# Eight-core gated scan layer: an own order of work for the last three tiles, with half of the gate projection in the first quarter of the tile

## The chip, the cores and the metric

The kernel runs on the 8 cores of one Trainium2 chip, each with 16 of the 128 sequences; the cores don't talk to each other. The metric is the device time in microseconds of the slowest core; it is the median of the runs where there are several.

## What is computed

```python
xr, gate = jnp.split(x @ W_in.T, 2, axis=-1)
xr = xr + t_emb[:, None, :]
xc = silu(causal depthwise conv of 4 taps over the sequence (xr) + b_conv)
xn = (xc - mean) / jnp.sqrt(var + 1e-05) * ln_g + ln_b
Bm, Cm, dt = jnp.split(xn @ W_xproj.T, 3, axis=-1)
dt = jnp.tanh(dt @ W_dt.T + b_dt) * 0.01
Ad = 1.0 + dt * (-jnp.tanh(A_log))
Bd = Bm * jnp.minimum(jnp.linalg.norm(xn, axis=-1, keepdims=True), 1.0)
def step(h, inputs):
    ad, bd, xt, ct = inputs
    h = jnp.clip(h * ad[:, :, None] + bd[:, :, None] * xt[:, None, :], -10.0, 10.0)
    yt = jnp.einsum('bd,bdh->bh', ct, h)
    return (h, yt)
y = ys + D * xn
out = x + y * silu(gate) @ W_out.T
```

Batch and sequence are 128 each, the model width 512, the inner width 1024, the state 16, all in float32. On PE the gate and the output projections are done as three products of rounded halves (high x high, high x low, low x high), so that each float32 operand is split into a high part (a copy to fp32r) and a low part (a subtraction).

## The kernel before, in words

A core works through its 128 time steps in TILES = 16 tiles of TS = 8 steps. Two tiles share one chunk of input projection and convolution (CHUNKS = 8). The work is pipelined by hand: while tile T runs its scan, the engines prepare tile U = T + 1 (transposes, statistics, normalisation, coefficients) and finish tile V = T - 1 (gating, transposing, output projection). Chunk f of the input projection is made in the two tiles before it is needed; from tile 13 on there is none left (`conv` is false). Each engine runs one program, in order; the order is written out in the loop `for T in range(TILES)` of each block, and engines meet by semaphores.

On PE (`tensor` block) a tile is: eight `spread(T, m)`, m = 0 to 7 (line 453), which multiply coefficients into `px` for two updates each; four `contract(T, u)` (line 466), which sum the states into `py`; between them the work for U and V: `turn_xc` (394) and `project_parts`/`project_sum` (402, 409) for U, `turn_yg` (480) and `project_out` (493) for V, `turn_coefs` (432) and `turn_wd` (440) for U, and the gate projection of T itself, `gate(h, first, end, T)` (421), 12 matmuls for each half h. Before, `gate(0, ...)` stands behind spread 5 and `gate(1, ...)` behind spread 6 and 7. The matmuls that aren't scan work share two PSUM banks `wb[0]`, `wb[1]`; `bank_orders()` lists in which order each is used, and `vacant`, `filled` and `read_out` turn this list into semaphore values.

On DVE a tile is 16 `update(T, i)` (1044), two for each spread, each waiting for its spread; after them `read_y(V)` (1050, pair 0), `low_yg(V)` (1055, pair 1), `projections(U)` (949, 954), `expand(U)` (966, 969, pair 3), `decays(U)` (pair 4), `input_coefs(U)` (pair 5), `low_coefs(U)` (pair 6), `limits(U)` (pair 7). `contract(T, 0)` overwrites `py`, so it waits for both `low_yg(V)`.

On ACT a tile begins with `copy_xc(0, U)` and `copy_xc(1, U)` (637), `copy_xp` (643), `square_deviations` (652), then `copy_yg(V)` (696), `normalise(U)` (656), and only then `high_gate_x(T)` (665), which splits the gate projection's input, `square`/`high_part` (687, 691), `copy_out(V)` (671), `silu_gate` (677) and `copy_coefs` (714). On POOL it begins with `mean(U)` (826, 828), `apply_gate(V)` (881), `inverse_std` and `affine` (847, 849); `low_gate_x(T)` (842) stands behind `skip_term(U)` (855), ahead of `low_part(U)` (869), and `add_residual(V)` (874) follows.

SP issues all DMAs, in order: `load_residual(V)`; `load_gate(T)` (285, 256 KB), which waits until POOL has gated V's output, since its target `xg` is half of `sg`; `stack_first(U)`, 12 copies of xhi (296) and 12 of the low parts (302) behind `hi_done` and `lo_done`; `store(V)` (325) behind `out_added`; and `stack_last(U)`, 4 and 4 more copies that wait for the last spread of tile T.

Of the kernel before, what the change touches and what calls it, by code (L numbers as in the profile page):

```python
# [5 lines left out]
F32 = mybir.dt.float32  # L6
F32R = mybir.dt.float32r
BF16 = mybir.dt.bfloat16
ALU = mybir.AluOpType
# [26 lines left out]
PAIRS = ITEMS // 2  # L36
HROWS = P // 2
# [3 lines left out]
def bank_orders():  # L41
# [3 lines left out]
    for T in range(TILES + 1):  # L45
# [12 lines left out]
        if T < TILES:  # L58
            orders[0] += [("ga0", T), ("ga1", T)]
# [21 lines left out]
def build(nc, xT, xgate, xtok, temb, w_in, w_conv, b_conv, ln_g, ln_b, g_rows, b_rows, d_rows, w_x, w_x3,  # L81
          w_dt, b_dt, a_log, w_out, ident, mask, out):
    with ExitStack() as ctx:
# [62 lines left out]
        x3 = sg[:, 0:3 * P].rearrange("p (v x) -> p v x", v=3)  # L146
        zero = sb("zero", [P, TS])
# [99 lines left out]

        def apart(eng):

            eng.nop(nofuse=True)  # L250
# [26 lines left out]
        def _(sp):  # L277
# [5 lines left out]
            def load_gate(T):  # L283
                wait_above_zero(sp, yg_done, 2 * T)
                sp.dma_start(xg, xgate[T]).then_inc(xg_loaded, 16)
# [69 lines left out]
            for T in range(TILES):  # L355
# [3 lines left out]
                if T > 0:  # L359
                    load_gate(T)  # L360
# [6 lines left out]
                if U < TILES:  # L367
                    stack_last(U)
            load_residual(TILES - 1)
# [4 lines left out]
        def _(pe):  # L374
# [51 lines left out]
            def turn_coefs(U):  # L426
# [4 lines left out]
                for v in range(3):  # L431
                    mm = nc.tensor.transpose(ps[:, v * P:(v + 1) * P], x3[:, v, :], idn[:])
# [97 lines left out]
            for T in range(TILES):  # L530
# [54 lines left out]
                gate(1, 1, KD, T)  # L585
            contract(TILES - 1, NU - 1)
# [6 lines left out]
        def _(act):  # L593
# [69 lines left out]
            def high_gate_x(T):  # L663
                act.wait_ge(xg_loaded, 16 * (T + 1))
                nc.scalar.activation(xg_hi[:], xg, ACT.Copy).then_inc(xg_high, 1)
# [82 lines left out]
            for T in range(TILES):  # L748
# [47 lines left out]
                silu_gate(1, T)  # L796
            copy_yg(0, TILES - 1)
# [3 lines left out]
        def _(pool):  # L801
# [38 lines left out]
            def low_gate_x(T):  # L840
                pool.wait_ge(xg_high, T + 1)
                nc.gpsimd.tensor_tensor(xg_lo[:], xg, xg_hi[:].bitcast(F32), ALU.subtract).then_inc(xg_low, 1)
# [73 lines left out]
            for T in range(TILES):  # L916
# [23 lines left out]
                if conv:  # L940
                    convolve(q + 1, f)

        @block.vector
        def _(dve):
# [12 lines left out]
            def expand(U):  # L957

                dve.wait_ge(th_done, U + 1)
                dve.wait_ge(nrm_done, U + 1)  # L960
# [5 lines left out]
                nc.vector.scalar_tensor_tensor(x3[:, 0, :].rearrange("p (b d) -> p b d", b=NB), row_b, nrm[:], places, ALU.mult, ALU.mult)  # L966
                for v in (1, 2):
                    row = q48[:, v * DS:(v + 1) * DS].unsqueeze(1).to_broadcast([P, NB, DS])
                    ins = nc.vector.tensor_tensor(x3[:, v, :].rearrange("p (b d) -> p b d", b=NB), row, places, ALU.mult)  # L969
# [179 lines left out]
            for T in range(TILES):  # L1149
                U, V = T + 1, T - 1  # L1150
                prepare, finish = U < TILES, V >= 0
                for m in range(PAIRS):
# [17 lines left out]
                    if m == 5 and prepare:  # L1170
                        input_coefs(U)
# [74 lines left out]
```

## Time and profile before

| what | value |
|---|---|
| median of 2 runs | 656.4 us (656.23 to 656.57) |
| the profiled execution | 657.47 us, span of its slowest core (5) 655.7 us |
| spans of the 8 cores | 649.0 to 655.7 us |
| busy share of the span | PE 91%, DVE 78%, POOL 61%, PEld 56%, ACT 52% |
| mean granted TensorE clock, core 5 | 0.951 |
| chain that ended last, by engine | PE 55%, ACT 18%, DVE 11%, POOL 5%, issue 5% |

Times in rows are microseconds from the start of the span of core 5. In a timeline or chain row the first number is the start, the second the duration of all instructions merged in it (their number is behind the x), and what stands in brackets is the idle time of the engine before the first and what ended it. "issue" is time in which the engine waited for nothing that the profile shows. PEclk 1.00 is TensorE's full clock of 2.4 GHz, 0.50 is 1.2 GHz.

### The profile page before, as it was taken

The page shows a single profiled execution, that of the slowest core. Times are in us where ns is not written, and L with a number is a line of the kernel's source. Part 1 is how long each engine was busy: PE and PEld are TensorE (multiplying, and loading weights), DVE is VectorE, ACT ScalarE, POOL GpSimd, SP SyncE. Part 2 cuts the span into 40 slices and gives each one's busy share as a digit, 9 for nine tenths or more (in the row PEclk, how much of TensorE's full clock was granted, in tenths as well). Part 3 has the DMA queues.
Part 4 walks back from the last instruction along what each step waited for, and adds up shares of the span by engine and source line. Part 5 has one row for each costly group of instructions (what it writes and reads, how often), then busy time and mean ns, then how long its engine had stood idle before and what let it go on. Part 6 is the DMA issues. An engine that isn't in the chain of part 4 may idle for free.

```text
span 655.7 us, 10734 instructions; the slowest of 8 cores (649.0 to 655.7 us)
## 1 busy us (share of the span) xinstructions
PE 598.6 (91%) x3520; PEld 367.0 (56%) x3520; DVE 508.3 (78%) x787; ACT 340.4 (52%) x813; POOL 401.8 (61%) x360
## 2 busy tenths in 40 slices
PE   4937699999999999999999999999999988979696
PEld 3835456665565656565566556565656644535344
DVE  1835978887979797979888797979798887968654
ACT  0255528566583849384755758284937562432101
POOL 4167654858676775958586867778595856170200
PEclk9955989999999999999999999999999997979789
DMA  7932212131222312231213221222212121221200
GB/s 188 280 120 80 66 44 71 48 105 60 81 60 69 98 57 73 64 116 55 92 41 94 76 77 58 73 93 63 76 60 87 52 95 34 80 65 42 72 29 20
DMA packets 33895, 50.98 MB, mean 78 GB/s; under 512 B 10400, under 2 KB 12832, under 8 KB 33840
## 3 DMA queue, kind: packets, MB, share of 16 engines
q1 hardware_dynamic: 33840, 50.30, 24.4%
q8 instruction: 28, 0.46, 0.3%
q14 instruction: 27, 0.22, 0.1%
HBM read 20.90 MB, written 4.19 MB: 38 GB/s over the span
## 4 chain that ended last, share of the span: by engine, by line
PE 55%; ACT 18%; DVE 11%; POOL 5%; issue 5%; DMA 2%; SPq 2%; DVEq 0%; ACTq 0%; POOLq 0%
PE py L466 13%; PE wb L421 11%; PE wb L493 9%; PE wb L383 8%; PE px L453 7%; DVE st L1044 5%; ACT cf L714 3%; DVE sg L969 2%; ACT later L600 2%; DMA st<-in_w_in 2%; ACT later L617 2%; PE wb L394 2%; PE wb L402 2%; ACT xct L629 2%; POOL dx L881 2%
## 5 line engine op out<-in xcount | busy, mean ns | idle before, releaser
L1044 DVE CUSTOM_DVE_ANT_0 st<-px,st,lim 128x1024 f32<-128x1024 f32 x254 | 329.2, 1338 | 78.8 <-PE px L453 77.5
L383 PE MATMUL wb<-xt,win 128*128 128x256 f32 x512 | 129.2, 405 | 11.4 <-DMA win<-in_w_in 9.0
L466 PE MATMUL py<-st,lhc 128*32 128x512 f32 x1024 | 130.2, 628 | 2.4 <-issue 2.0
L383 PEld LDWEIGHTS wb<-xt,win 128*128 128x128 f32 x512 | 99.5, 201 | 31.4 <-DMA win<-in_w_in 9.0
L818 POOL TENSOR_TENSOR tap<-tap,later 128x512 f32<-128x512 f32 x78 | 94.6, 1213 | 8.1 <-ACT later L617 4.0
L453 PE MATMUL px<-stack,cf 32*128 32x512 f32 x512 | 79.6, 504 | 13.9 <-DVE st L1044 12.4
L453 PEld LDWEIGHTS px<-stack,cf 32*128 32x128 f32 x512 | 32.5, 184 | 61.5 <-issue 37.7
L617 ACT ACTIVATE later<-wb,wc 128x256 f32<-128x256 f32 x156 | 64.2, 507 | 0.0
L714 ACT ACTIVATE cf<-wb 64x512 fp32r<-64x512 f32 x64 | 37.9, 593 | 48.9 <-PE wb L440 47.8
L466 PEld LDWEIGHTS py<-st,lhc 128*32 128x32 f32 x1024 | 27.7, 112 | 59.4 <-issue 58.5
L826 POOL TENSOR_TENSOR nmean<-sums 128x1 f32<-128x1 f32 x16 | 3.6, 227 | 91.2 <-ACT xn L637 91.2
L421 PE MATMUL wb<-wg_hi,xg_hi 128*128 128x512 f32 x128 | 55.4, 432 | 2.0 <-ACT xn L671 2.0
L493 PE MATMUL wb<-wo_hi,yt_hi 128*128 128x512 f32 x128 | 56.3, 440 | 0.2 <-DVE yt_lo L1055 0.2
L493 PE MATMUL wb<-wo_lo,yt_hi 128*128 128x512 f32 x128 | 51.8, 404 | 0.0
L677 ACT ACTIVATE sg<-wb 128x512 f32<-128x512 f32 x32 | 19.1, 597 | 62.9 <-PE wb L421 61.3
L493 PE MATMUL wb<-wo_hi,yt_lo 128*128 128x512 f32 x128 | 51.5, 402 | 0.0
L421 PE MATMUL wb<-wg_hi,xg_lo 128*128 128x512 f32 x128 | 50.6, 395 | 0.0
L421 PE MATMUL wb<-wg_lo,xg_hi 128*128 128x512 f32 x128 | 50.6, 395 | 0.0
L847 POOL TENSOR_TENSOR xn<-xn,grow 128x1024 f32<-128x1024 f32 x15 | 35.7, 2383 | 19.5 <-ACT xn L656 19.5
L881 POOL TENSOR_TENSOR dx<-dx,sg 128x512 f32<-128x512 f32 x30 | 37.6, 1274 | 12.8 <-DVE dx L1050 12.8
L493 PEld LDWEIGHTS wb<-wo_hi,yt_hi 128*128 128x128 f32 x128 | 25.2, 197 | 33.9 <-issue 29.7
L671 ACT ACTIVATE xn<-wb 128x512 f32<-128x512 f32 x15 | 9.0, 597 | 62.8 <-PE wb L493 62.8
(124 smaller groups left out, 960.8 us busy)
## 6 DMA issues: line engine op xcount, KB each, us to landing
stack<-xhi SPq DMA_DIRECT2D x256, 64.0 KB, 1.9
stack<-xn SPq DMA_DIRECT2D x256, 32.0 KB, 1.8
xt<-in_xT SPq DMA_DIRECT2D x8, 512.0 KB, 4.6
sg<-in_xgate SPq DMA_DIRECT2D x16, 256.0 KB, 2.8
res<-in_xtok SPq DMA_DIRECT2D x16, 256.0 KB, 2.9
out<-res SPq DMA_DIRECT2D x16, 256.0 KB, 2.3
win<-in_w_in SPq DMA_DIRECT2D x4, 512.0 KB, 9.0
st<-in_w_in SPq DMA_DIRECT2D x1, 2048.0 KB, 14.3
```

Of the source, the lines that this page charges most:

```text
L383: mm = nc.tensor.matmul(wb[bank][:, part * CH:(part + 1) * CH], win[:, kd, blk * P:(blk + 1) * P], xt[f % 2][:, kd, :], start=(kd == 0), s ...
L421: mm = nc.tensor.matmul(wb[bank][:], a[:, kd, :], b[:, kd, cols], start=(kd == 0 and a is xg_hi and b is wg_hi), stop=(kd == KD - 1 and a ...
L453: mm = nc.tensor.matmul(px[g][:, h * HALF:(h + 1) * HALF], cf[rows, u, s, :], stack[rows, u, s, :], start=True, stop=True, tile_position=( ...
L466: mm = nc.tensor.matmul(py[sg_ * QROWS:(sg_ + 1) * QROWS, h * HALF:(h + 1) * HALF], lhc[T % 2][:, sg_, u, :], state(u, s, g)[:, h * HALF:( ...
L493: mm = nc.tensor.matmul(wb[bank][:], a[:, blk, :], b[:, blk, :], start=(blk == 0 and b is wo_hi and a is yt_hi), stop=(blk == KI - 1 and a ...
L617: ins = nc.scalar.activation(dst, src[:, part], ACT.Copy, scale=wc[:, blk, TAPS - 1 - tap:TAPS - tap])
L677: nc.scalar.activation(sg[:, h * HALF:(h + 1) * HALF], wb[bank][:], ACT.Silu)\
L714: nc.scalar.activation(cf[h * HROWS:(h + 1) * HROWS, :, s, :], wb[bank][rows, :].rearrange("p (u x) -> p u x", u=NU), ACT.Copy).then_inc(c ...
L818: nc.gpsimd.tensor_tensor(acc, acc, later[q % 2][tap - 1][:, :, :, 0:n].rearrange("p k n x -> p (k n) x"), ALU.add)\
L847: nc.gpsimd.tensor_tensor(xn[p][:], xn[p][:], grow[:], ALU.mult).then_inc(aff_step, 1)
L881: nc.gpsimd.tensor_tensor(dx[V % 2][:, cols], dx[V % 2][:, cols], sg[:, cols], ALU.mult).then_inc(yg_done, 1)
L1044: nc.vector._custom_dve(ADD_SAT, out=state(u, s, g), in0=px[g][:], in1=before, s0=lim[T % 2][:, 0, col:col + 1], s1=lim[T % 2][:, 1, col:c ...
```

## The change

Tiles 13, 14 and 15 (QUIET = 13 and up) leave the common loops and get loops of their own on PE, ACT, POOL and DVE. No arithmetic is added or dropped.

- PE: half of `gate(0, ...)` goes between `project_parts` and `turn_yg(0)`, ahead of spread 2, and its rest ahead of `contract(T, 0)`, behind `turn_yg(1)` and `project_sum`. In tile 15, which prepares nothing, one of four steps stands ahead of spread 1 and the rest ahead of `turn_yg(0)`. `project_out(0)` and `(1)` go behind spread 3, `(2)` and `(3)` around spread 5 (behind it in tile 15). Half of `gate(1, ...)` stays behind spread 6 and the other half behind spread 7; in tile 15 all of it stands behind spread 7.
- The first gate half uses bank 1 instead of bank 0 in these tiles.
- ACT: `high_gate_x(T)` becomes the first instruction of the tile; `silu_gate(0, T)` comes right behind `normalise(U)`.
- POOL: `low_gate_x(T)` becomes the first.
- DVE: `low_yg` and `projections` go from behind pair 1 to behind pair 2, `expand` from pair 3 to pair 4, `decays` from pair 4 to pair 5.
- SP: the gate input of tiles 13 to 15 is loaded into two buffers that the convolution no longer uses, and its load is issued behind `stack_last(U)` of the tile before, without the wait for `yg_done`. The rows that `expand` writes get a place of their own too, from tile 14's on.

```diff
+QUIET = TILES - TPC - 1
...
         if T < TILES:
-            orders[0] += [("ga0", T), ("ga1", T)]
+            orders[0 if T < QUIET else 1] += [("ga0", T)]
+            orders[0] += [("ga1", T)]
         if U < TILES:
             orders[1] += [("sm", U), ("wt", U)]
...
         x3 = sg[:, 0:3 * P].rearrange("p (v x) -> p v x", v=3)
+        xg_late = [later[b][0][:].rearrange("p k n x -> p (k n x)")[:, 0:DM].rearrange("p (k x) -> p k x", k=KD) for b in range(2)]
+        x3_late = later[0][1][:].rearrange("p k n x -> p (k n x)")[:, 0:3 * P].rearrange("p (v x) -> p v x", v=3)
...
+        def gate_x(T):
+
+            return xg if T < QUIET else xg_late[T % 2]
+
+        def spread_rows(U):
+
+            return x3 if U <= QUIET else x3_late
+
...
             def load_gate(T):
-                wait_above_zero(sp, yg_done, 2 * T)
-                sp.dma_start(xg, xgate[T]).then_inc(xg_loaded, 16)
+                if T < QUIET:
+                    wait_above_zero(sp, yg_done, 2 * T)
+                else:
+                    sp.wait_ge(conv_done, 4 * CHUNKS)
+                    sp.wait_ge(xg_low, T - 1)
+                sp.dma_start(gate_x(T), xgate[T]).then_inc(xg_loaded, 16)
 
...
                 if V >= 0:
                     load_residual(V)
-                if T > 0:
+                if 0 < T < QUIET:
                     load_gate(T)
...
@@ -366,6 +382,8 @@
                     store(V)
                 if U < TILES:
                     stack_last(U)
+                if QUIET <= U < TILES:
+                    load_gate(U)
             load_residual(TILES - 1)
...
+            for T in range(QUIET, TILES):
+                U, V = T + 1, T - 1
+                prepare = U < TILES
+                spread(T, 0)
+                contract(V, NU - 1)
+                if prepare:
+                    turn_xc(0, U)
+                    turn_xc(1, U)
+                else:
+                    gate(0, 0, 1, T)
+                spread(T, 1)
+                if prepare:
+                    project_parts(U)
+                    gate(0, 0, 2, T)
+                else:
+                    gate(0, 1, KD, T)
+                turn_yg(0, V)
+                spread(T, 2)
+                turn_yg(1, V)
+                if prepare:
+                    project_sum(U)
+                    gate(0, 2, KD, T)
+                contract(T, 0)
+                spread(T, 3)
+                project_out(0, V)
+                project_out(1, V)
+                spread(T, 4)
+                contract(T, 1)
+                if prepare:
+                    project_out(2, V)
+                spread(T, 5)
+                if not prepare:
+                    project_out(2, V)
+                project_out(3, V)
+                if prepare:
+                    turn_coefs(U)
+                spread(T, 6)
+                contract(T, 2)
+                if prepare:
+                    gate(1, 0, 2, T)
+                spread(T, 7)
+                if prepare:
+                    turn_wd(U)
+                    gate(1, 2, KD, T)
+                else:
+                    gate(1, 0, KD, T)
...
                 act.wait_ge(xg_loaded, 16 * (T + 1))
-                nc.scalar.activation(xg_hi[:], xg, ACT.Copy).then_inc(xg_high, 1)
+                nc.scalar.activation(xg_hi[:], gate_x(T), ACT.Copy).then_inc(xg_high, 1)
...
+            for T in range(QUIET, TILES):
+                U, V = T + 1, T - 1
+                prepare = U < TILES
+                high_gate_x(T)
+                if prepare:
+                    copy_xc(0, U)
+                    copy_xc(1, U)
+                    copy_xp(U)
+                    square_deviations(U)
+                copy_yg(0, V)
+                copy_yg(1, V)
+                if prepare:
+                    normalise(U)
+                silu_gate(0, T)
+                if T + 2 < TILES:
+                    silu_tile(T + 2)
+                if prepare:
+                    square(U)
+                    high_part(U)
+                    tanh_dt(U)
+                copy_out(V)
+                if prepare:
+                    high_coefs(U)
+                    copy_coefs(U)
+                silu_gate(1, T)
...
+            for T in range(QUIET, TILES):
+                U, V = T + 1, T - 1
+                prepare = U < TILES
+                low_gate_x(T)
+                if prepare:
+                    mean(U)
+                apply_gate(V)
+                if prepare:
+                    inverse_std(U)
+                    affine(U)
+                    norm(U)
+                    skip_term(U)
+                    low_part(U)
+                add_residual(V)
...
             def expand(U):
 
                 dve.wait_ge(th_done, U + 1)
+                if U > QUIET:
+                    dve.wait_ge(conv_done, 4 * CHUNKS)
                 dve.wait_ge(nrm_done, U + 1)
...
+            for T in range(QUIET, TILES):
+                U, V = T + 1, T - 1
+                prepare = U < TILES
+                for m in range(PAIRS):
+                    update(T, 2 * m)
+                    update(T, 2 * m + 1)
+                    if m == 0:
+                        read_y(V)
+                    if m == 2:
+                        low_yg(0, V)
+                        low_yg(1, V)
+                        if prepare:
+                            projections(U)
+                    if m == 4 and prepare:
+                        expand(U)
+                    if m == 5 and prepare:
+                        decays(U)
                         input_coefs(U)
                     if m == 6 and prepare:
                         low_coefs(U)
```

## Rows read from the trace of the kernel before

**Rows 1.** The cores: span and mean granted TensorE clock, the slowest core

```profile
core 5: 655.7 us, clock 0.951
```

**Rows 2.** Busy us (count) of PE, PEld, DVE, ACT, POOL; clock; DMA: four stretches

```profile
492.00:530.00 38.00, 37.72 (x234) 23.50 (x232) 32.03 (x47) 23.52 (x58) 27.39 (x25) 1.00 0.22 68
530.00:567.00 37.00, 31.43 (x189) 16.97 (x185) 31.49 (x43) 14.78 (x29) 16.61 (x15) 0.91 0.20 64
567.00:604.60 37.60, 32.81 (x189) 17.45 (x189) 29.23 (x44) 12.60 (x25) 16.50 (x15) 0.86 0.21 64
604.60:642.00 37.40, 30.50 (x156) 14.90 (x160) 23.09 (x21) 4.58 (x8) 5.06 (x4) 0.86 0.14 48
```

**Rows 3.** Timeline of PE: start us, us, line, operation, count, [idle before]

```profile
529.57 0.59 PE L453 MATMUL px<-stack,cf 32*128 32x512 f32 x4
...
539.54 1.92 PE L466 MATMUL py<-st,lhc 128*32 128x512 f32 x16 [0.86 <-issue]
...
566.88 0.53 PE L453 MATMUL px<-stack,cf 32*128 32x512 f32 x4
...
570.73 1.09 PE L402 MATMUL wb<-xct,wxw 128*64 128x128 f32 x16
572.97 0.66 PE L480 MATMUL py<-idn,dx 128*128 128x128 f32 x4 [1.14 <-POOL dx L881]
...
604.52 0.57 PE L453 MATMUL px<-stack,cf 32*128 32x512 f32 x4
...
641.70 1.92 PE L466 MATMUL py<-st,lhc 128*32 128x512 f32 x16 [0.41 <-DVE st L1044]
```

**Rows 4.** Chain of work that ended last: start us, us, what

```profile
533.12 1.27 ACT xn L637 x4
...
564.84 2.11 PE wb L421 x9
...
569.89 1.27 ACT xn L637 x4
...
571.69 2.46 POOL dx L881 x2
...
576.46 3.64 PE py L466 x16
```

**Rows 5.** Timeline of SP's DMA issues, tiles 13 and 14

```profile
533.76 2.57 SPq L302 DMA_DIRECT2D stack<-xn  x4
...
559.73 7.30 SPq L302 DMA_DIRECT2D stack<-xn  x12
...
567.74 2.40 SPq L296 DMA_DIRECT2D stack<-xhi  x4
...
574.17 0.33 SPq L285 DMA_DIRECT2D sg<-in_xgate  x1
```

**Rows 6.** The gate input's load, line 285, all 16: time from issue to landing

```profile
DMA to landing us min/median/max: 2.6/2.8/16.7
```

**Rows 7.** Timeline of ACT, tile 14

```profile
579.00 0.63 ACT L665 ACTIVATE xg_hi<-sg 128x512 fp32r<-128x512 f32 x1 [2.23 <-DMA sg<-in_xgate]
...
582.88 1.06 ACT L691 ACTIVATE xhi<-xn 128x1024 fp32r<-128x1024 f32 x1
```

**Rows 8.** Timeline of DVE, tile 14, and line 969 over the run

```profile
571.30 2.59 DVE L1044 CUSTOM_DVE_ANT_0 st<-px,st,lim 128x1024 f32<-128x1024 f32 x2
...
575.67 0.69 DVE L1055 TENSOR_TENSOR yt_lo<-py,yt_hi 128x512 fp32r<-128x512 f32 x1 [0.69 <-ACT yt_hi L696]
...
587.53 2.65 DVE L969 TENSOR_TENSOR sg<-q,msk 128x128 f32<-128x128 f32 x2
...
L969 DVE TENSOR_TENSOR sg<-q,msk x32: 276/1290/2446, 48.7 to 589.9; 128x128 f32<-128x128 f32 x32
```

**Rows 9.** DVE busy in 592.90:594.50 (decays) and 597.50:598.70 (coefficients), tile 14

```profile
sum 2.80, DVE 2.23; mean DVE 1.11
```

**Rows 10.** Timeline of POOL, tile 15

```profile
615.20 1.27 POOL L842 TENSOR_TENSOR xg_lo<-sg,xg_hi 128x512 fp32r<-128x512 f32 x1 [3.60 <-ACT xg_hi L665]
```

More of the change, by code:

```diff
@@ L431, in turn_coefs @@
                 for v in range(3):
-                    mm = nc.tensor.transpose(ps[:, v * P:(v + 1) * P], x3[:, v, :], idn[:])
+                    mm = nc.tensor.transpose(ps[:, v * P:(v + 1) * P], spread_rows(U)[:, v, :], idn[:])
                 mm.then_inc(bank_ready[bank], 1)
@@ L529, in _ @@
             turn_wd(0)
-            for T in range(TILES):
+            for T in range(QUIET):
                 U, V = T + 1, T - 1
@@ L747, in _ @@
             copy_coefs(0)
-            for T in range(TILES):
+            for T in range(QUIET):
                 U, V = T + 1, T - 1
@@ L841, in low_gate_x @@
                 pool.wait_ge(xg_high, T + 1)
-                nc.gpsimd.tensor_tensor(xg_lo[:], xg, xg_hi[:].bitcast(F32), ALU.subtract).then_inc(xg_low, 1)
+                nc.gpsimd.tensor_tensor(xg_lo[:], gate_x(T), xg_hi[:].bitcast(F32), ALU.subtract).then_inc(xg_low, 1)
             def affine(U):
@@ L915, in _ @@
             low_wo(1)
-            for T in range(TILES):
+            for T in range(QUIET):
                 U, V = T + 1, T - 1
@@ L965, in expand @@
                 row_b = q48[:, 0:DS].unsqueeze(1).to_broadcast([P, NB, DS])
-                nc.vector.scalar_tensor_tensor(x3[:, 0, :].rearrange("p (b d) -> p b d", b=NB), row_b, nrm[:], places, ALU.mult, ALU.mult)
+                nc.vector.scalar_tensor_tensor(spread_rows(U)[:, 0, :].rearrange("p (b d) -> p b d", b=NB), row_b, nrm[:], places, ALU.mult, ALU.mult)
                 for v in (1, 2):
                     row = q48[:, v * DS:(v + 1) * DS].unsqueeze(1).to_broadcast([P, NB, DS])
-                    ins = nc.vector.tensor_tensor(x3[:, v, :].rearrange("p (b d) -> p b d", b=NB), row, places, ALU.mult)
+                    ins = nc.vector.tensor_tensor(spread_rows(U)[:, v, :].rearrange("p (b d) -> p b d", b=NB), row, places, ALU.mult)
                 ins.then_inc(x3_done, 1)
@@ L1148, in _ @@
             projections(1)
-            for T in range(TILES):
+            for T in range(QUIET):
                 U, V = T + 1, T - 1
@@ L1170, in _ @@
                     if m == 5 and prepare:
+                        input_coefs(U)
+                    if m == 6 and prepare:
+                        low_coefs(U)
+                    if m == 7 and prepare:
+                        limits(U)
+            for T in range(QUIET, TILES):
[15 more added lines that the diff above has]
+                        decays(U)
                         input_coefs(U)
```

## The prediction

> **What bounds the kernel now.** I read the page's whole-run rows first, then the busy table cut at the tiles, then the chain of work that ended last, then each engine's timeline over the last three tiles. The cores' view says which core is the slowest [rows 1]; everything below is that one, core 5. The change touches tiles 13, 14 and 15. Tile 13's first spread starts at 529.57, tile 14's at 566.88, tile 15's at 604.52, and the last contraction (tile 15, u=3) at 641.70 [rows 3]; the periods are 37.3, 37.6 and 37.2 us. The busy table shows that PE is not full in them (31.4, 32.8 and 30.5 us busy) and runs at a mean clock of 0.91, 0.86 and 0.86, where the tiles before run at 1.00 [rows 2]. A mean of 0.86 over 37.5 us is 10.5 us at the lower level (1.2 GHz) instead of 2.4, so some 5 us of each tile are lost to the clock and another 5 to 7 us to PE's idle time. That is what there is to win, at most 3 x 10 us.
>
> The chain shows where a tile's first quarter goes [rows 4]: ACT copies the turned xc (line 637) at tile start + 3.0, POOL gates the previous y behind it (line 881, 2.46 us), PE turns it (line 480), and the contraction of the new tile (line 466) starts 6.6 us after the start of the ACT copy, at half clock (3.64 us against 1.92 elsewhere). So ACT's copy at the start of a tile is on the path that sets the end. This is the reader's point: whoever delays that copy delays the tile.
>
> **The change, part by part.** PE's work is the same: no matmul is added or removed. Four things move.
>
> *The gate matmuls.* Six (tile 15: all twelve) of the first gate half go ahead of turn_yg, spread 2 and project_out. Nine take 2.11 us [rows 4], 0.234 each, so six are 1.4 us. They fill the gap in which PE waits for POOL (1.14 us before the first turn in tile 14 [rows 3]). But they need xg_lo of the same tile.
>
> *The gate input.* So high_gate_x moves to the head of ACT's tile and low_gate_x to the head of POOL's, and on SP the load moves from behind load_residual (waiting for yg_done) to behind stack_last of the tile before. That is the step I judge decisive. stack_last waits for the last spread of the running tile, and issues 4 + 4 DMAs: 2.40 and 2.57 us [rows 5], 4.9 together. The load then takes 2.6 us at least, 2.8 in the median to land [rows 6]. ACT and POOL, strictly in order, wait for it before copying xc. For tile 13: SP ends stack_last at 533.76 + 2.57 = 536.33 [rows 5], the load lands at 539.2, xg_hi takes 0.6 [rows 7], and copy_xc starts at a13 = 539.8. Before, it started at 533.12 [rows 4]: 6.7 us late. Queued behind the waiting ACT instruction are both copies of xc, copy_xp, the squares, copy_yg and normalise. POOL's mean and apply_gate wait too, PE waits at project_parts (its bank is freed by the copy), and spread 2, behind it on PE, starves DVE. The cover is gone: before, ACT asked for this load only behind normalise, and its wait there (2.23 us in tile 14, [rows 7]) held nothing on the path.
>
> *From the copy to the next tile.* After copy_xc(0): 0.6 for the copy, 1.1 project_parts (1.09, [rows 3]), 1.4 gate, 0.4 turn_yg, 0.5 spread 2: 4.0 us at full clock. PE has then idled for 5 us, and in this kernel much less (in tile 14 1.14 us before turn_yg and 0.43 before the contraction, [rows 3, 4]) precedes a contraction at half clock. At half clock those 3.4 us of PE are 6.2, so spread 2 ends at a + 6.8. Then DVE: two updates 2.6 [rows 8], two low_yg of 0.69 [rows 8], 1.35 (low_yg now comes after updates 4 and 5, and the contraction overwrites py, so it waits): a + 10.7. Then contraction 1.85, spread 3 0.45, project_out 2.8, spread 4 0.5: a + 16.3. From there DVE sets the pace: updates 2.6, expand 3.4 (tile 14, [rows 8]), updates 2.6, decays and input_coefs 2.4 (now together; 2.23 busy [rows 9] and the gaps between them), updates 2.6, low_coefs 0.4, half an update pair 1.3, started 0.2 ahead: 15.1. Next tile's first spread at a + 31.4. Before, the same stretch took 604.52 - 569.89 = 34.6. So the new order is worth 3.2 us per tile, but it starts 6.7 us late in tile 13.
>
> *The second round.* The delay feeds itself, since the xhi of the next tile is late too. hi_done came 14.05 us after the copy (569.89 to 583.94 [rows 4, 7]); with copy_yg(1) behind the gate and half clock I get 15.6. SP then issues 12 + 12 stack DMAs, 7.3 + 7.3 us (24 of 0.61; the 12 low ones took 7.30 [rows 5]), the store 0.6, stack_last 4.9, the gate load 2.85 and xg_hi 0.6: a14 = a13 + 15.6 + 23.5 = 578.9, against 569.89. Tile 15 starts at 578.9 + 31.4 = 610.3. Its gate input lands at 578.9 + 38.5 = 617.4, xg_hi and xg_lo (0.6, 1.27 [rows 10]) put the first gate matmul at 619.3. In tile 15 this stands ahead of spread 1, so DVE stands still from 612 on. From there 1.4 to 1.6 (three gates, spread), nine gates 3.8 at half clock, turn_yg and spread 1.0, updates and low_yg 4.0, contraction 1.85, then PE and DVE alternately to the last contraction, 16: 28.3. It starts at 647.6, against 641.70: +5.9 us. The tail behind it is unchanged.
>
> *Bounds of this sum.* If PE's clock did not fall in the new gap, each of the three stretches is 2 to 2.8 us shorter (6.2 to 3.4): the end comes to about +0. If the new waits (2 us before the first contraction, 2.2 + 0.7 before spread 6) each bring the clock down, contraction and project_out cost 1.85 and about 1 us more, and contraction 2 about 1.6: up to +4 per tile, of which 1 us hides under the SP chain, so +15 at most. The mean clocks of rows 2 come to 6.7 and 10.5 us at the lower level in a tile now, with PE's present waits. I take most of the first, and half of the second: +5 + 3 = +8.
>
> A pair of smaller costs: the copy of xg (0.6 on ACT) and xg_lo (1.3 on POOL) stand ahead of the path but were there before; the second is hidden behind copy_xc's 1.3 us. The tile buffers that are swapped cost nothing: same sizes, and conv_done is long reached. Expand's two tensor_tensors took 2.65 us in tile 14, and one took 0.28 to 2.45 us over the run [rows 8], so its three operations cost 0.8 to 7.4 us; at its new place after pair 4 I keep tile 14's, with 0.7 for the first operation: 3.4.
>
> The Trainium skill, GPSIMD Engine Reference, § 1 Specifications, says that GpSimd's SBUF interfaces are shared with VectorE and contended by DVE instructions with two SBUF inputs; expand is one, and the spread of its durations agrees. By that rule expand at its new place is short wherever POOL has finished low_part: up to 2.5 us a tile back, 5 in the two tiles that have it, which is a part of rival (b).
>
> The same skill, TensorE: Matmul & The Clock Gate, § HAM oscillation, says that a loop in which the array waits on a DMA once per round starts each round with the clock down. By that rule the change creates such a wait in each of its three tiles, and the end is +6 rather than the +0 of the full clock; rows 2 agree in kind, the clock falling in tiles with PE waits and not in full ones.
>
> **How it stands to the median.** The profiled execution took 657.47 us against a span of 655.7; the median of the runs is 656.4. I add the +8 to the median: 664.5.
>
> **Rivals.**
> (a) *The load comes in time and the gate fills the gap; faster.* It decides at the landing: if xg_hi could run before the turned xc is ready, at tile start + 3.0, the tile would last 3.5 + 28.6 (the a + 31.4 above at full clock) = 32 to 34 us against 37.4. Three tiles: 10 us less, 646. For it: PE's idle and slow time in rows 2. Against it: rows 5 put stack_last's end at tile start + 5.7 to + 6.8 before the load is even issued. Before, no path instruction waited for such a load, so a gain needs it to be 5 us sooner than its place allows. Chance 0.10.
> (b) *The late load costs, but the clock holds in most gaps, or expand at its new place is the short one (3 x 0.28 us for 3.4, [rows 8]): about even, 652 to 657.* For it: in tile 13 the contraction at 539.54 still took 1.92 us though PE had waited for POOL twice just before it, and 0.86 us directly ahead [rows 3]. Chance 0.10.
> (c) *The late load costs and clock or SP chain make it worse in each tile:* +13 and more, 669.5 to 677. For it: tile 14's gate load, in one row, took from 574.17 to 578.9 to land instead of 2.8 [rows 5, 7, 6]; 2 us more in three tiles is +6. Chance 0.13.
> My forecast, the late load with one fall of the clock per tile, 657 to 669.5: 0.67.
>
> **Numbers.** A measurement of this kernel can tell about 2% (13 us) from no change. Faster by more needs (a) at its best: 0.03. Slower by more is (c): 0.13. Within: 0.84. The range leaves out most of (a) and the end of (c): 654.5 to 672.
>
> **What the profile after would show.** Right: ACT's high_gate_x in tiles 13 to 15 preceded by 5 us or more of idle time ended by the DMA sg/later<-in_xgate; PE idle before project_parts (tiles 13, 14) and before the first gate matmul (tile 15); tile starts near 571, 610 and the last contraction near 650; SP's gate load issued directly behind stack_last. Wrong: ACT copying xc at tile start + 3 to 4; a period under 36 us. If the periods are 36 to 37 though ACT waits, my DVE path after spread 4 is too long.

## The result, and the profile after

The changed kernel takes 670.89 us (median of 9 runs, 669.82 to 680.75) where the kernel before takes 657.09 us beside it (median of 8): a ratio of 1.0204, 95% interval 1.0189 to 1.0218, so it is slower by about 13 us; whether by more than 2%, the interval leaves open. The chips that ran the experiments further down granted some cores a lower clock in many executions, so their ratios have wide intervals, and I compare the last three tiles: of these two kernels on the slowest core, of the others on a core whose clock was among the highest of its execution. The profiled execution of the changed kernel took 669.25 us; its slowest core is core 2, with a span of 667.5 us. The cores' view shows that this is no matter of one core: the medians of both dies are 666, against 651 and 651.5 before.

```profile
core 2: 667.5 us, clock 0.949
...
die 0 (median of its cores): 665.8 us, clock 0.949
die 1 (median of its cores): 666.1 us, clock 0.951
```

I cut core 2's span at the first spread of tiles 13, 14 and 15 and at the last contraction, as in [rows 2]. Columns: stretch, its length, busy us (count) of PE, PEld, DVE, ACT and POOL, mean granted clock, DMA share, GB/s.

```profile
528.28:571.12 42.84, 32.12 (x186) 17.99 (x185) 26.18 (x44) 14.21 (x28) 16.54 (x15) 0.84 0.16 56
571.12:611.15 40.03, 30.71 (x186) 17.42 (x186) 27.81 (x44) 12.51 (x25) 16.54 (x15) 0.91 0.17 60
611.15:653.48 42.33, 28.77 (x153) 14.61 (x152) 23.39 (x22) 4.62 (x8) 5.01 (x4) 0.84 0.13 43
sum 125.20, PE 91.60 PEld 50.01 DVE 77.38 ACT 31.34 POOL 38.09; mean PE 30.53 PEld 16.67 DVE 25.79 ACT 10.45 POOL 12.70
```

Before, these three tiles took 37.31, 37.64 and 37.18 us [rows 3]; they take 42.84, 40.03 and 42.33 now, 125.20 against 112.13. These 13.1 us are the whole loss: tile 13 starts 1.3 us earlier than before, and the 14.0 us behind the last contraction are the same. On all eight cores the three tiles take 110.9 to 112.1 us before and 122.9 to 126.2 now. PE's busy time is about the same (91.6 us against 94.7), the clock is no better (0.84, 0.91, 0.84 against 0.91, 0.86, 0.86), and DVE's busy time fell. What grew is waiting.

The chain of work that ended last says for what. Before, a tile's first quarter went ACT, POOL, PE [rows 4]; in tile 13 it now goes through SP's last copy and the load of the gate input:

```profile
535.02 0.59 SPq L318
...
535.71 2.96 DMA later<-in_xgate
...
539.22 0.68 ACT xn L701 x2
...
539.95 1.98 PE wb L420 x16
...
550.01 2.53 PE py L484 x16
```

SP's timeline (start, duration of the issues, count) shows the load behind stack_last, and behind the store, in tiles 14 and 15. What [rows 5] had issued 1.6 us behind stack_last is issued right behind it, but now somebody waits for it:

```profile
577.14 0.52 SPq L301 DMA_DIRECT2D later<-in_xgate  x1
...
611.46 1.37 SPq L341 DMA_DIRECT2D out<-res  x1
...
615.41 2.49 SPq L318 DMA_DIRECT2D stack<-xn  x4
617.99 0.53 SPq L301 DMA_DIRECT2D later<-in_xgate  x1
```

ACT's timeline has, in the brackets of line 729 (before 665, [rows 7]), waits of 7.59, 6.90 and 7.52 us for this load. Its line 755 makes the next tile's xhi:

```profile
538.69 0.63 ACT L729 ACTIVATE xg_hi<-later 128x512 fp32r<-128x512 f32 x1 [7.59 <-DMA later<-in_xgate]
...
553.96 1.06 ACT L755 ACTIVATE xhi<-xn 128x1024 fp32r<-128x1024 f32 x1
...
579.94 0.63 ACT L729 ACTIVATE xg_hi<-later 128x512 fp32r<-128x512 f32 x1 [6.90 <-DMA later<-in_xgate]
...
595.09 1.06 ACT L755 ACTIVATE xhi<-xn 128x1024 fp32r<-128x1024 f32 x1
...
620.58 0.63 ACT L729 ACTIVATE xg_hi<-later 128x512 fp32r<-128x512 f32 x1 [7.52 <-DMA later<-in_xgate]
```

On PE's timeline the first spread of a tile, project_parts (tile 15: the first gate matmul) behind its wait, and the contractions answer to [rows 3]. The wait is 7.26, 5.90 and 8.82 us; project_parts takes 1.98 and 1.97 us instead of 1.09:

```profile
528.28 0.59 PE L471 MATMUL px<-stack,cf 32*128 32x512 f32 x4
...
539.95 1.98 PE L420 MATMUL wb<-xct,wxw 128*64 128x128 f32 x16 [7.26 <-ACT xn L701]
...
571.12 0.87 PE L471 MATMUL px<-stack,cf 32*128 32x512 f32 x4
...
581.20 1.97 PE L420 MATMUL wb<-xct,wxw 128*64 128x128 f32 x16 [5.90 <-ACT xn L701]
...
611.15 0.86 PE L471 MATMUL px<-stack,cf 32*128 32x512 f32 x4
...
622.69 0.77 PE L439 MATMUL wb<-wg_hi,xg_hi 128*128 128x512 f32 x1 [8.82 <-POOL xg_lo L931]
...
632.91 3.50 PE L484 MATMUL py<-st,lhc 128*32 128x512 f32 x16 [3.54 <-issue]
...
653.48 1.92 PE L484 MATMUL py<-st,lhc 128*32 128x512 f32 x16
```

And DVE, which sets the pace of the rest of a tile, stands still for 10.59 us ahead of updates 4 and 5 of tile 13, since spread 2 is queued behind PE's wait. Its expand (lines 1071, 1074) has become cheaper, 0.83 us and 2.33. In tile 14 before it took 3.4: 0.71 for the first operation and the 2.65 of [rows 8]:

```profile
546.11 2.60 DVE L1149 CUSTOM_DVE_ANT_0 st<-px,st,lim 128x1024 f32<-128x1024 f32 x2 [10.59 <-PE px L471]
...
560.08 0.34 DVE L1071 SCALAR_TENSOR_TENSOR later<-q,nrm,msk 128x128 f32<-128x128 f32 x1
560.34 0.49 DVE L1074 TENSOR_TENSOR later<-q,msk 128x128 f32<-128x128 f32 x2
...
599.31 1.85 DVE L1071 SCALAR_TENSOR_TENSOR later<-q,nrm,msk 128x128 f32<-128x128 f32 x1
601.08 0.48 DVE L1074 TENSOR_TENSOR later<-q,msk 128x128 f32<-128x128 f32 x2
```

### The profile page after: what moved, and what is told of

Its sections match the earlier page's. It is cut to its first block, busy times and chain, and to the rows that moved or that the text cites. A ratio compares the mean times of both kernels' runs of the same rounds, so it can differ in the third digit from the quotient of the medians.

```text
span 667.5 us, 10739 instructions; the slowest of 8 cores (661.4 to 667.5 us)
## 1 busy us (share of the span) xinstructions
PE 592.9 (89%) x3520; PEld 366.4 (55%) x3520; DVE 501.1 (75%) x787; ACT 339.9 (51%) x813; POOL 402.0 (60%) x360
## 4 chain that ended last, share of the span: by engine, by line
PE 48%; ACT 18%; DVE 11%; issue 8%; POOL 6%; SPq 4%; DMA 3%; DVEq 0%; ACTq 0%; POOLq 0%
PE wb L439 11%; PE py L484 10%; PE wb L511 8%; PE wb L401 7%; PE px L471 6%; DVE st L1149 5%; ACT later L664 2%; ACT later L681 2%; DVE sg L1074 2%; DMA st<-in_w_in 2%; PE wb L420 2%; ACT cf L778 2%; SPq L318 2%; ACT xct L693 2%; PE wb L412 2%
## 5 line engine op out<-in xcount | busy, mean ns | idle before, releaser
L401 PE MATMUL wb<-xt,win 128*128 128x256 f32 x512 | 126.8, 400 | 10.5 <-DMA win<-in_w_in 8.2
L484 PE MATMUL py<-st,lhc 128*32 128x512 f32 x1024 | 125.3, 607 | 7.8 <-issue 7.8
L401 PEld LDWEIGHTS wb<-xt,win 128*128 128x128 f32 x512 | 98.0, 198 | 29.5 <-DMA win<-in_w_in 8.2
L439 PE MATMUL wb<-wg_hi,xg_hi 128*128 128x512 f32 x128 | 57.2, 447 | 10.3 <-POOL xg_lo L931 8.8
L439 PE MATMUL wb<-wg_lo,xg_hi 128*128 128x512 f32 x128 | 52.0, 406 | 0.0
L439 PEld LDWEIGHTS wb<-wg_hi,xg_hi 128*128 128x128 f32 x128 | 24.9, 195 | 32.4 <-issue 25.3
```

Source lines behind the costliest of these rows:

```text
L401: mm = nc.tensor.matmul(wb[bank][:, part * CH:(part + 1) * CH], win[:, kd, blk * P:(blk + 1) * P], xt[f % 2][:, kd, :], start=(kd == 0), s ...
L439: mm = nc.tensor.matmul(wb[bank][:], a[:, kd, :], b[:, kd, cols], start=(kd == 0 and a is xg_hi and b is wg_hi), stop=(kd == KD - 1 and a ...
L484: mm = nc.tensor.matmul(py[sg_ * QROWS:(sg_ + 1) * QROWS, h * HALF:(h + 1) * HALF], lhc[T % 2][:, sg_, u, :], state(u, s, g)[:, h * HALF:( ...
```

## The experiments

The table gives, for one core of each profiled execution, the length of tile 13, of tile 14, and from tile 15's first spread to the last contraction. The column behind their sum has the lowest and highest sum of the execution's eight cores. They lie up to 6 us apart, so a difference of 1 or 2 us between two kernels counts only where all cores show it.

| kernel | tile 13 | tile 14 | tile 15 | sum | sum, all cores | ratio to before (95%) |
|---|---|---|---|---|---|---|
| before | 37.31 | 37.64 | 37.18 | 112.1 | 110.9 to 112.1 | |
| the change | 42.84 | 40.03 | 42.33 | 125.2 | 122.9 to 126.2 | 1.0204 (1.0189 to 1.0218) |
| e3_input_only | 44.48 | 43.67 | 43.93 | 132.1 | 129.6 to 134.3 | 1.0353 (1.0259 to 1.0447) |
| e2_split_behind | 40.78 | 40.89 | 42.49 | 124.2 | 123.4 to 126.0 | none |
| e4_gap_filled | 40.85 | 39.22 | 42.71 | 122.8 | 118.5 to 124.3 | 1.0173 (1.007 to 1.0277) |
| e8_expand_pair3 | 46.89 | 41.80 | 33.21 | 121.9 | 116.7 to 121.9 | 1.0236 (1.0043 to 1.0429) |
| e7_old_order_early | 40.18 | 36.40 | 37.22 | 113.8 | 112.7 to 115.6 | 1.007 (0.9932 to 1.0209) |
| e6_load_by_store | 34.95 | 36.53 | 36.97 | 108.5 | 107.9 to 112.3 | 1.0079 (1.0007 to 1.0151) |
| e1_load_early | 36.97 | 32.30 | 32.94 | 102.2 | 100.5 to 104.6 | 0.9768 (0.9648 to 0.9888) |
| e1_again | 34.29 | 32.25 | 32.93 | 99.5 | 99.5 to 103.6 | 0.9875 (0.9775 to 0.9975) |
| e5_yg_pair1 | 34.29 | 30.55 | 31.33 | 96.2 | 93.6 to 96.2 | 0.9843 (0.9769 to 0.9917) |
| e5_again | 32.38 | 30.62 | 30.23 | 93.2 | 93.2 to 94.7 | 0.974 (0.9588 to 0.9892) |
| e9_spread_first | 32.33 | 30.60 | 29.41 | 92.3 | 92.3 to 95.9 | 0.9723 (0.9628 to 0.9818) |

### The load's place alone: e1_load_early

```diff
+                if QUIET < U < TILES:
+                    sp.wait_ge(xg_loaded, 16 * U)
+                    load_gate(U)
                 if U < TILES:
                     stack_first(U)
                 if V >= 0:
                     store(V)
+                if U == QUIET:
+                    load_gate(U)
                 if U < TILES:
                     stack_last(U)
-                if QUIET <= U < TILES:
-                    load_gate(U)
```

Beside this, copy_out of the last three tiles waits for `stacked[NU - 1]`.

> The changed kernel, but SP issues the gate input's load earlier: tile 13's ahead of stack_last(13), tiles 14's and 15's ahead of stack_first of the tile before (with a wait for the previous load, which has long landed); copy_out waits for the last stack copies, which SP's order gave it before. The matmul order stays that of the change. Theory 1 (the load's place behind stack_last costs the time): ACT's high_gate_x no longer waits 7 us, copy_xc runs at tile start + 3 to 4, the three tiles take 34 to 36.5 us instead of 42.8, 40.0 and 42.3, and the kernel takes 648 to 654 us, 17 or more less than the change and below the kernel before. Rival (the new order of matmuls or the vector work moved behind pair 2 to 5 costs the time): 665 us or more.

The three tiles take 102.2 us, 23.0 less than in the change and 9.9 less than before. Core 6's stretches, columns as above:

```profile
525.27:562.24 36.97, 31.68 (x187) 17.49 (x186) 26.17 (x44) 14.21 (x28) 16.59 (x15) 0.91 0.21 72
562.24:594.54 32.30, 28.83 (x187) 15.86 (x187) 27.91 (x44) 12.53 (x25) 16.66 (x15) 1.00 0.22 74
594.54:627.48 32.94, 27.24 (x153) 13.71 (x153) 23.39 (x22) 4.53 (x8) 5.09 (x4) 0.95 0.15 47
```

ACT's line 732 waits 2.16 us in tile 13 and not at all in tiles 14 and 15. For tile 13 the convolution still uses the buffer when stack_first is issued, so its load stands behind the store, 2.3 us after the tile's start:

```profile
530.22 0.63 ACT L732 ACTIVATE xg_hi<-later 128x512 fp32r<-128x512 f32 x1 [2.16 <-DMA later<-in_xgate]
...
564.05 0.62 ACT L732 ACTIVATE xg_hi<-later 128x512 fp32r<-128x512 f32 x1
...
596.36 0.62 ACT L732 ACTIVATE xg_hi<-later 128x512 fp32r<-128x512 f32 x1
```

The place of one DMA makes the difference between a loss of 13 and a gain of 10 us in these tiles. The same kernel measured once more:

> e1_load_early once more, beside the others of this call, since the first measurement's interval was wide. Its three tiles took 102 us against 112 before and 125 in the changed kernel, so 646 to 649 us where the kernel before takes 656 to 658: ratio 0.983 to 0.987. If that ratio lies above 0.99, the tiles' sum on one core doesn't carry over to the slowest core.

Its ratio is 0.9875 (0.9775 to 0.9975), just above the range I gave. Its tile 13 is 2.7 us shorter on this core, which is no more than the cores of one execution differ in tile 13 (34.2 to 38.1 us in e1_load_early). The size of the gain in the slowest core's time stays uncertain, its sign does not.

### The square of order and load: e3_input_only, e7_old_order_early

e3_input_only is the kernel before with the change's input handling and none of its matmul or vector order:

```diff
+                if T >= QUIET:
+                    high_gate_x(T)
                 if prepare and T > 0:
                     copy_xc(0, U)
```

and the same for low_gate_x on POOL, the load and its buffers as in the change.

> The kernel before in all matmul and vector order, with only the gate input moved as in the change: own buffers in tiles 13 to 15, its load behind stack_last of the tile before, high_gate_x first on ACT and low_gate_x first on POOL. Theory 1 (the move of the input alone costs more than the change's whole loss, the matmul order gives some back): each of tiles 13 and 14 is 6 to 8 us longer, and tile 15, where only copy_yg queues behind the wait and the gate matmuls don't, 6 to 9: 672 to 680 us, slower than the change. Rival (order of the matmuls is at fault): 657 to 662 us.

132.1 us, 20 more than before, 6.0 to 7.2 in each tile. The sum over its three stretches on core 6, with PE's, PEld's, DVE's, ACT's and POOL's busy time:

```profile
sum 132.08, PE 98.62 PEld 50.81 DVE 79.05 ACT 31.94 POOL 38.56; mean PE 32.87 PEld 16.94 DVE 26.35 ACT 10.65 POOL 12.85
```

e7_old_order_early is this with the load placed as in e1_load_early.

> The order of matmuls and vector work of the kernel before, gate input in its own buffers and split at the head of ACT's and POOL's tile, but loaded early as in e1_load_early. It closes the square of old and new order by late and early load. Theory: the early load removes nearly all of the 20 us that the late load cost the old order, so the time is that of the kernel before, within 3 us; then the new order alone is worth what e1_load_early has over this, 8 to 12 us. Rival: the split at the head of the tile helps or hurts by itself (xg_lo at POOL's head delays apply_gate by 1.3 us), and it is 4 us or more off the kernel before.

113.8 us, 1.7 more than before; the ratio of 1.007 cannot be told from 1. But core 2 is on the short side: the mean of the eight cores is 114.3 us against 111.5 before, and all of the difference is in tile 13 (40.2 to 41.1 us against 37.1 to 37.6), where ACT still waits 1.93 us for the load at the head of its tile. So the rival has a part in it, some 3 us. The same row of its core 2:

```profile
sum 113.80, PE 96.00 PEld 50.06 DVE 82.47 ACT 31.88 POOL 38.26; mean PE 32.00 PEld 16.69 DVE 27.49 ACT 10.63 POOL 12.75
```

So the square is complete. With the old order of matmuls the early load gives 113.8 and the late one 132.1; with the new order 102.2 and 125.2. The late load costs 18 to 23 us, the new order gives 7 with the late load and 11.6 with the early one; the means of the eight cores give 18 to 22, 7 and 12. The change is the sum of a good move and a bad one, and the bad one is the larger.

### Where the wait acts: e2_split_behind

```diff
-                high_gate_x(T)
                 if prepare:
                     copy_xc(0, U)
                     ...
                     square_deviations(U)
+                high_gate_x(T)
                 copy_yg(0, V)
```

and low_gate_x behind apply_gate on POOL.

> The changed kernel with its late load, but on ACT high_gate_x stands behind square_deviations, and on POOL low_gate_x behind apply_gate, so that nothing for the next tile queues behind the load on these engines; PE still asks for xg_lo ahead of turn_yg and spread 2. Theory 1a (what costs is ACT's queue behind the wait): copy_xc at tile start + 3.5 and the next tile's xhi 5 us earlier, so 659 to 663 us. Theory 1b (PE's own wait for xg_lo, with spread 2 behind it, costs as much as ACT's): PE waits until the same landing plus 1.9 us, DVE's second gap stays 8 us or more, and the time is 666 to 671 us. Since SP's chain starts at hi_done, and normalise here stands behind copy_yg and so behind PE's wait, I lean to 1b: 668 us.

No ratio came of it; its shortest execution took 669.81 us, and on core 5 (clock 0.956, span 664.8 us) the three tiles take 124.2 us, 1.0 less than in the change, and no less on the mean of the cores (124.8 against 125.0). project_parts runs at once behind spread 1, but PE then waits for xg_lo 6.38 us, and six matmuls of the first gate half stand ahead of the turned y and of spread 2. DVE's wait ahead of updates 4 and 5 is still 9.65, 9.58 and 9.05 us:

```profile
530.96 1.09 PE L420 MATMUL wb<-xct,wxw 128*64 128x128 f32 x16
538.43 0.77 PE L439 MATMUL wb<-wg_hi,xg_hi 128*128 128x512 f32 x1 [6.38 <-POOL xg_lo L931]
```

Freeing ACT and POOL is no help while PE asks for the same input at the same place. Theory 1b holds. Two steps of ACT still stand behind PE's wait here: copy_yg needs the turned y, and normalise stands behind it.

### The load ahead of stack_last: e6_load_by_store

```diff
+                if QUIET <= U < TILES:
+                    load_gate(U)
                 if U < TILES:
                     stack_last(U)
-                if QUIET <= U < TILES:
-                    load_gate(U)
```

Here too copy_out waits for the last stack copies.

> The changed kernel with one line moved: the gate input's load ahead of stack_last instead of behind it, in all three tiles (copy_out waits for the last stack copies as in e1_load_early). If the load's place on SP is the cause, each landing comes earlier by stack_last's 5.0 us and, as it no longer waits for the last spread, somewhat more; the wait on ACT falls from 7.5 us to about 2.5 in tile 13 and, since each tile's chain then starts sooner, about 2 in tiles 14 and 15; time 651 to 659 us, between the change and e1_load_early. If only a load ahead of all stack copies helps: 664 us or more.

108.5 us, between the change and e1_load_early, as expected of the tiles. On the cores of the die with the full clock the spans are 649.7 to 653.4 us, where the change had 661.4 to 667.5. The load (line 301) is issued 0.7 us after tile 14's first spread (564.64) instead of 6.0 us after it (577.14 - 571.12), and ACT waits 2.84 us instead of 6.90 (1.67 and 2.33 in tiles 13 and 15):

```profile
565.35 0.37 SPq L301 DMA_DIRECT2D later<-in_xgate  x1
...
568.26 2.42 SPq L318 DMA_DIRECT2D stack<-xn  x4
```

The measured ratio, 1.0079, lies above the range I gave (659 us is 1.003), and above 1 although the tiles are 3.6 us shorter than before (2.3 on the mean of the cores); no run shows why. The tiles themselves go down step by step with the load's place, on every core: 125, 108, 102 us.

### The clock in the wait: e4_gap_filled

```diff
                 if prepare:
-                    turn_xc(0, U)
-                    turn_xc(1, U)
+                    turn_xc(0, U, 1, False)
+                    turn_xc(1, U, 1, False)
                 else:
+                    fill_bank(T, 60)
                     gate(0, 0, 1, T)
                 spread(T, 1)
                 if prepare:
+                    turn_xc(0, U, 5)
+                    turn_xc(1, U, 5)
                     project_parts(U)
```

> The changed kernel with its late load, and PE kept busy in the wait: in tiles 13 and 14 the eight transposes of xc are repeated (five times behind spread 1, the banks told ready after the last), in tile 15 60 transposes go into the empty gate bank ahead of the wait for xg_lo. The results are the same. Theory (the clock that falls in the wait costs 2 to 3 us per tile on top of the wait): project_parts 1.1 us instead of 1.97, the six gate matmuls 1.4 instead of 2.6, the first contraction 1.9 in all tiles, and 661 to 666 us. Rival (DVE and the SP chain hide the slow matmuls): 669 to 671 us.

The tiles take 40.85, 39.22 and 42.71 us: 2.0 and 0.8 less than in the change, and in tile 15 0.4 more. project_parts takes 1.09 us again in tile 13. In tile 15 the fill (6.77 us) ends 2.6 us before the input is there, and the first gate matmuls, spread 1 and the first contraction still run at half clock (the contraction in 3.41 us, behind a wait of 3.54):

```profile
535.82 1.09 PE L428 MATMUL wb<-xct,wxw 128*64 128x128 f32 x16 [2.76 <-ACT xn L712]
...
606.86 6.77 PE L421 MATMUL wb<-idn,xct 128*128 128x128 f32 x60
616.25 0.60 PE L447 MATMUL wb<-wg_hi,xg_hi 128*128 128x512 f32 x1 [2.62 <-POOL xg_lo L942]
...
626.38 3.41 PE L492 MATMUL py<-st,lhc 128*32 128x512 f32 x16 [3.54 <-issue]
```

So the clock adds 1 to 2 us to a wait of 6 to 7, less than the 2 to 3 I expected. On the mean of the eight cores the fill takes the three tiles from 125.0 to 121.5 us, 3.5 of a loss of 13.5: the larger part of the loss is the wait itself. The contraction's half clock in tile 15, another 1.5 us, belongs to a later wait, the one for low_yg, which the fill doesn't cover.

### The vector work's new places: e5_yg_pair1, e8_expand_pair3

Both start from e1_load_early. e5_yg_pair1 takes low_yg, and with it projections, which stands in the same branch, back to their old place:

```diff
-                    if m == 2:
+                    if m == 1:
                         low_yg(0, V)
                         low_yg(1, V)
```

> e1_load_early with low_yg and projections behind DVE's pair 1 again, as in the kernel before. In e1_load_early PE waits 1.8 to 3.3 us for these two subtractions ahead of contraction 0, because they stand behind updates 4 and 5. Theory: contraction 0 starts 2 us sooner and spread 3 about 1.5 us, so 3 to 5 us less than e1_load_early. Rival: DVE's own wait for the turned y (about 1 us) costs as much as PE gains: within 1 us of it.

96.2 us instead of 102.2, more than the 3 to 5 I expected, and a ratio of 0.9843 (0.9769 to 0.9917).

> e5_yg_pair1 once more. Its first two tiles took 34.3 and 30.6 us against 37.0 and 32.3 in e1_load_early, so 4 to 7 us less than that: 640 to 643 us, ratio 0.974 to 0.980. Rival: the gain is in the noise of disturbed cores, ratio as e1_again's.

93.2 us against 99.5 in e1_again beside it, 0.974 (0.9588 to 0.9892). The move of low_yg and projections behind updates 4 and 5 thus cost the new order 6 us in three tiles, 7.6 on the mean of the cores. Not all of it is PE's wait for contraction 0: in tile 14 expand takes 0.83 us in e5_yg_pair1, where it took 2.48 in e1_load_early.

> e1_load_early with expand and decays behind pairs 3 and 4 again, as in the kernel before. Theory: at pair 3 DVE asks for the tanh and the norm before ACT and POOL have them and reads beside POOL's multiplications, so expand takes 2.5 to 5 us instead of 0.85 to 2.5, and the kernel is 1 to 5 us slower than e1_load_early. Rival: the vector order from pair 3 on makes no difference, within 1 us.

121.9 us instead of 102.2 (119.7 instead of 102.7 on the mean of the cores), and far more than I expected. expand did take 4.95 us (2.28 + 2.67), beside POOL's skip_term and low_part, instead of 0.83 to 2.5. As large is a wait I had not seen: decays, behind pair 4, waits 4.38 us for the transposed coefficients (line 453), which in the new order PE makes behind spread 5 and project_out:

```profile
552.26 2.28 DVE L1076 SCALAR_TENSOR_TENSOR later<-q,nrm,msk 128x128 f32<-128x128 f32 x1
554.47 2.67 DVE L1079 TENSOR_TENSOR later<-q,msk 128x128 f32<-128x128 f32 x2
...
564.02 0.36 DVE L1093 TENSOR_REDUCE wb<-wb 128x8 f32<-128x64 f32 x2 [4.38 <-PE wb L453]
```

The traces show how the 9.9 us of tile 13 build up (46.89 us against 36.97 in e1_load_early). Counted from the tile's start, updates 6 and 7 come at the same time, updates 8 and 9 are 3.9 us late behind expand, and updates 10 and 11 8.3 us late behind decays' wait. One microsecond comes back, and the last two updates are 10.5 us late, after 3.33 us of waiting for spread 7: that stands on PE behind a contraction at half clock (3.64 us) and six gate matmuls. The new matmul order needs decays behind pair 5; this part of the change is not free to be taken back alone.

### Spread 1 ahead of the gate matmuls in tile 15: e9_spread_first

```diff
-                else:
-                    gate(0, 0, 1, T)
                 spread(T, 1)
                 if prepare:
                     project_parts(U)
                     gate(0, 0, 2, T)
                 else:
-                    gate(0, 1, KD, T)
+                    gate(0, 0, KD, T)
```

on top of e5_yg_pair1.

> e5_yg_pair1 with spread 1 of tile 15 ahead of all twelve gate matmuls of its first half, so that DVE's pair 1 doesn't queue behind PE's wait for xg_lo (1.2 us and 0.7 us of matmuls in e5). Theory: tile 15 is 1 to 2 us shorter, 0 to 2 us less than e5_again. Rival: PE's work ahead of contraction 0 is the bound, no difference.

Tile 15 takes 29.41 us, 0.8 less than in e5_again and less than the 1 to 2 I expected, but on every core (29.4 against 29.8 to 30.3). The ratio is 0.9723 (0.9628 to 0.9818), 2 to 4% faster than the kernel before, and not to be told from e5_again's. Its three tiles are on core 5:

```profile
527.88:560.21 32.33, 29.05 (x187) 15.85 (x187) 26.24 (x44) 14.27 (x28) 16.97 (x15) 1.00 0.25 81
560.21:590.81 30.60, 29.18 (x186) 16.00 (x186) 26.43 (x44) 12.52 (x25) 17.05 (x15) 1.00 0.25 78
590.81:620.22 29.41, 26.37 (x154) 13.80 (x153) 23.40 (x22) 4.52 (x8) 5.12 (x4) 1.00 0.17 55
```

The clock is full in all three. 92.3 us against 112.1 is the gain of the change's idea with its load early and low_yg and projections at their old place.

## Why the prediction was right, and where its terms were off

I forecast 664.5 us and slower; it is 670.9, with the sign and the mechanism as forecast and the loss, 13.8 us, larger than the 8 I gave. The time lies within the outer range (654.5 to 672) by 1.1 us only, above the 657 to 669.5 that I called my forecast, and in the range of rival (c), to which I gave 0.13. The sum itself came to 5.9 us, and 3 were put on it by judgement. Point by point:

**The late load on the path: right, and shown.** copy_xc of tile 13 starts 10.9 us after the tile's first spread (539.22 - 528.28); I had 10.2 (539.8 - 529.57). The chain goes through the load, and e1_load_early and e7_old_order_early take the loss away by moving it alone. SP's issue is at + 7.4 rather than + 6.8.

**From the copy to the next tile, 31.4: right within 0.7 us,** 31.9 in tile 13 (571.12 - 539.22) and 30.7 in tile 14. Inside, two errors cancel: expand took 0.83 and 2.33 us, not 3.4, and contraction 0 of tile 13 took 2.53 us, not 1.85, behind a wait of 2.28. That the sum came out so close is in part luck. By the rule that I drew from the Trainium skill, GPSIMD Engine Reference, § 1 Specifications, expand was due to be short at its new place wherever POOL has finished low_part. The trace agrees: 0.83 us in tile 13, where low_part ended at 559.89, ahead of expand (560.08), and 2.33 in tile 14, where low_part ran until 601.02. e8_expand_pair3 has the other side, 4.95 us beside skip_term and low_part.

**The second round: the term that was mis-sized.** I let 15.6 us pass from copy to xhi (553.96 + 1.06 - 539.22 = 15.8 measured, and 15.7 in tile 14) and took 20.1 us for SP from there to the load's issue. It was 22.1 in tile 13 (577.14 - 555.02) and 21.8 in tile 14 (617.99 - 596.15): in the former the first twelve copies took 8.62 us instead of 7.3, in the latter the store 1.37 instead of 0.6, and in both there are gaps between the groups of issues. The gate matmul of tile 15 so stands 11.5 us behind the tile's start (622.69 - 611.15) where I had 9.0.

**Tile 15: the other mis-sized term.** From that matmul to the last contraction I had 28.3 us; it took 30.8 (653.48 - 622.69). The 10.2 us up to contraction 0 (632.91) are as I had them, low_yg and its wait of 3.54 us included. 1.6 of the difference is contraction 0 at half clock (3.50 us for 1.92) behind this wait, and 1.1 is the stretch behind it, 17.1 us for my 16. Taken together, tile 15 took 42.3 us against my 37.3, half of it by the late gate matmul, and that is most of the 7.2 us between my sum of 5.9 and the 13.1 that the tiles lost. My list had these falls of the clock as half likely; this one came. The place of low_yg I had in the sum but did not name as a cost of the change: with the early load, taking it back wins 1.6 us in tile 15 in e5_yg_pair1, 2.6 on the mean of the cores.

**The clock:** I priced one fall at 2 to 2.8 us a tile. e4_gap_filled measures 2.0 and 0.8. It is the smaller part of the loss. By the rule in the Trainium skill, TensorE: Matmul & The Clock Gate, § HAM oscillation, that a loop waiting for a DMA in each round starts each round with the clock down, half clock was due behind each load; the trace agrees (project_parts 1.98 and 1.97 us against 1.09, and the first gate matmul of tile 15 0.77 us against 0.48 where the clock is full).

**The rivals.** (a), that the load comes in time and the gate fills the gap, I priced at 10 us less. It did not happen, but e1_load_early, which makes its condition true, gives 9.9 us less in the three tiles. (b) had the clock hold and expand short: expand was, the clock was not. (c), 13 us and more, is where the time came out, by SP's chain and tile 15's clock, which it names, and not by the slow landing that I priced it with: the load landed in 2.96, 2.8 and 2.6 us.

## What to carry to other kernels

When a consumer is moved to the head of an in-order queue, its producer must be ahead of the head too: look up on the queue that issues the load what the instruction in front of it waits for, since a load behind an instruction that waits for the end of the previous tile can't be early however free its buffer is. Test the order and the load apart; here the one gained 7 to 12 us and the other lost 18 to 23, and the sum hid a gain of 1 to 2%, and of 2 to 4% with low_yg and projections at their old place. And where work is moved behind two more updates, ask which engine waits for its result next.

## What the runs showed that was not expected

The price of expand depends on what POOL is doing more than on its size: the same three DVE operations on 128x128 elements took 0.83 us, 2.33 and 4.95. Two POOL rows of e8_expand_pair3 (core 5) and one of the changed kernel (core 2, tile 14) stand beside them:

```profile
552.02 2.37 POOL L949 TENSOR_TENSOR dx<-xn,drow 128x1024 f32<-128x1024 f32 x1
554.54 2.44 POOL L963 TENSOR_TENSOR xn<-xn,xhi 128x1024 f32<-128x1024 f32 x1
...
598.62 2.40 POOL L958 TENSOR_TENSOR xn<-xn,xhi 128x1024 f32<-128x1024 f32 x1
```

Each slow operation ended within 0.2 us of the end of the POOL instruction beside it: at 554.54 where POOL's ended at 554.39, and at 601.16 where POOL's ended at 601.02. The two at line 1079 took 2.46 and 0.28 us, the first until POOL's subtraction was over. In tile 14 of e5_yg_pair1 it was the other way round: expand had begun (578.54) ahead of POOL's subtraction (578.77), took 0.83 us, and the subtraction took 2.75 us instead of 2.40. So an operation of 0.3 us can cost as much as what is left of POOL's instruction when it starts. No run was made to test this apart.

Taking expand and decays back by one pair cost 17 to 20 us, where I had expected 1 to 5, since expand ran beside POOL and decays ran into PE's new place for the coefficients' transposes.
